# Inverse norms of keys and queries by power operations on GpSimd; the image's gate products on VectorE

## The diff under test

The Newton iteration of VectorE (a guess from the bits of the squared norm, then three steps of three operations: 11 operations in each of three turns) is replaced by one `pow` with exponent -0.5 in each turn, on GpSimd. The products of the image's gates, four operations, go from GpSimd to VectorE; those of the text stay on GpSimd. The gaps of VectorE's chunks are dealt out again: the text's couplings now begin in the first gap of chunk 3, where the text's Newton operations began.

```diff
 # GpSimd
+            def inverse_norms(i, turn):
+                m = TURNS[i][turn]
+                pool.wait_ge(act_lanes, lane_no(i, turn) + 1)
+                pool.tensor_tensor(inv[i][:, m], both_norms(gt[i], STEPS[i])[:, m],
+                                   minus_half[:, 0:1].unsqueeze(2).to_broadcast([P, m.stop - m.start, STEPS[i]]),
+                                   ALU.pow).then_inc(pool_norm, 1)
...
             def query_decays(i):
-                pool.wait_ge(dve_newton, QUERIES_END[i])
+                pool.wait_ge(pool_norm, QUERIES_END[i])
+                pool.wait_ge((dve_gam, pool_gam)[i], C)
...
-            decays(0)
+            inverse_norms(0, 0)
             value_weights(0)
             deviation(0, 1)
             query_products(0)
...
             for part in solve[:POOL_AHEAD]:
                 part()
+            inverse_norms(0, 1)
             query_decays(0)
             queries(0, 0)
-            prepare = [lambda: queries(0, 1), lambda: decays(1), ...
+            prepare = [lambda: queries(0, 1), lambda: inverse_norms(1, 0), lambda: decays(1), ...
-PREPARE_PLAN = (3, 3, 3, 2, 2, 2, 1, 1, 0)
+PREPARE_PLAN = (3, 4, 3, 2, 2, 2, 1, 1, 0)
 # VectorE
-            def inverse_norms(i, turn):
-                newton = [lambda: dve.tensor_tensor(half_step, guess, guess, ALU.mult),
-                          lambda: dve.scalar_tensor_tensor(half_step, half_step, -0.5, n2, ALU.mult, ALU.mult),
-                          lambda: dve.scalar_tensor_tensor(guess, half_step, 1.5, guess, ALU.add, ALU.mult)]
-                runs = [lambda: dve.tensor_scalar(raw, n2.bitcast(I32), 1, None, ALU.logical_shift_right),
-                        lambda: dve.tensor_scalar(guess.bitcast(I32), raw, -1, MAGIC, ALU.mult, ALU.add), *newton * 3]
+            def first_decays():
+                n = CHUNKS[0]
+                alpha = gt[0][:, 0:STEPS[0]].rearrange("p (n c) -> p n c", c=C)
+                dve.wait_ge(act_lanes, lane_no(0, 0) + 1)
+                dve.wait_ge(pool_ones, 1)
+                dve.tensor_copy(gam[0][:, :, 0, 0], alpha[:, :, 0]).then_inc(dve_gam, 1)
+                for c in range(1, C):
+                    dve.wait_ge(dve_gam, c)
+                    dve.tensor_tensor(gam[0][:, :, c, 0:c + 1], gam[0][:, :, c - 1, 0:c + 1],
+                                      alpha[:, :, c:c + 1].to_broadcast([P, n, c + 1]), ALU.mult).then_inc(dve_gam, 1)
...
                 def betas():
-                    dve.wait_ge(dve_newton, KEYS_END[i])
+                    dve.wait_ge(pool_norm, KEYS_END[i])
...
-            keys_norms, queries_norms = inverse_norms(0, 0), inverse_norms(0, 1)
-            for part in (keys_norms[:2] + [lambda: variance(0, 1)] + keys_norms[2:] + [lambda: squared_norms(0, 1)]
-                         + couplings(0)):
+            variance(0, 1)
+            first_decays()
+            squared_norms(0, 1)
+            for part in couplings(0):
                 part()
             for n, part in enumerate(solving(0, 0)):
                 part()
-                queries_norms.pop(0)()
                 if n == 2:
                     gate_logits(1)
-            spread(queries_norms, [(0, 0, 0), (0, 0, 3), (0, 0, 4), (0, 1, 0)])
...
-            parts = inverse_norms(1, 0) + couplings(1) + solving(1, 0)
+            parts = couplings(1) + solving(1, 0)
             spread(parts, free(0, FILL_FROM)[:len(parts)])
```

More of the change, by code:

```diff
@@ L6 @@
 F32 = mybir.dt.float32
-I32 = mybir.dt.int32
 U32 = mybir.dt.uint32
@@ L52 @@
 QK = C * (C + 1) // 2
-MAGIC = 0x5F3759DF
-NEWTON = 2 + 3 * 3
 TURNS = ((slice(0, 1), slice(1, 2)), (slice(0, 2),))
-KEYS_END, QUERIES_END = (NEWTON, 3 * NEWTON), (2 * NEWTON, 3 * NEWTON)
+KEYS_END, QUERIES_END = (1, 3), (2, 3)
 G_KNORM, G_RSTD, G_KK = 2, 3, 4
@@ L213, in fused_block @@
         gt = per_tile("gt", lambda i: [P, columns(G_END, i)])
-        inv, newt = (per_tile(n, lambda i: [P, 2, STEPS[i]]) for n in ("inv", "newt"))
+        inv = per_tile("inv", lambda i: [P, 2, STEPS[i]])
         beta_v = per_tile("beta_v", lambda i: [P, STEPS[i]])
-        bits = per_tile("bits", lambda i: [P, 2, STEPS[i]], I32)
         gam = per_tile("gam", lambda i: [P, CHUNKS[i], C, C + 1])
@@ L306, in fused_block @@
                              "act_sums", "act_t9", "act_hs", "act_h1"))
-        (pool_const, pool_rstd, pool_kkp, pool_qkp, pool_gam, pool_beta, pool_xv, pool_xk, pool_solve, pool_X,
+        (pool_const, pool_ones, pool_norm, pool_rstd, pool_kkp, pool_qkp, pool_gam, pool_beta, pool_xv, pool_xk, pool_solve, pool_X,
          pool_kend, pool_gq, pool_qdec, pool_read, pool_hw) = (
-            sem(n) for n in ("pool_const", "pool_rstd", "pool_kkp", "pool_qkp", "pool_gam", "pool_beta", "pool_xv",
+            sem(n) for n in ("pool_const", "pool_ones", "pool_norm", "pool_rstd", "pool_kkp", "pool_qkp", "pool_gam", "pool_beta", "pool_xv",
                              "pool_xk", "pool_solve", "pool_X", "pool_kend", "pool_gq", "pool_qdec", "pool_read",
                              "pool_hw"))
-        (dve_const, dve_h, dve_xc, dve_vare, dve_x2, dve_kkp, dve_n2, dve_z, dve_newton, dve_beta, dve_gi, dve_bgi,
+        (dve_const, dve_h, dve_xc, dve_vare, dve_x2, dve_kkp, dve_n2, dve_z, dve_gam, dve_beta, dve_gi, dve_bgi,
          dve_first, dve_A, dve_xk, dve_solve, dve_X, dve_PQ, dve_prod, dve_sk, dve_w, dve_terms, dve_S, dve_o,
@@ L315, in fused_block @@
             sem(n) for n in ("dve_const", "dve_h", "dve_xc", "dve_vare", "dve_x2", "dve_kkp", "dve_n2", "dve_z",
-                             "dve_newton", "dve_beta", "dve_gi", "dve_bgi", "dve_first", "dve_A", "dve_xk", "dve_solve",
+                             "dve_gam", "dve_beta", "dve_gi", "dve_bgi", "dve_first", "dve_A", "dve_xk", "dve_solve",
                              "dve_X", "dve_PQ", "dve_prod", "dve_sk", "dve_w", "dve_terms", "dve_S", "dve_o",
@@ L837, in decay @@
                 act.wait_ge(dve_S, g + 1)
-                act.wait_ge(pool_gam, (i + 1) * C)
+                act.wait_ge((dve_gam, pool_gam)[i], C)
                 act.activation(terms[:, :, :, C], S[:, g], ACT.Copy, scale=gam[i][:, c, C - 1, 0:1])\
@@ L939, in _ @@
             pool.wait_ge(pool_const, POOL_CLEARED)
+            for i in range(TILES):
+                pool.memset(gam[i][:].rearrange("p n c m -> p n (c m)")[:, :, 1:C * (C + 1):C + 2], 1.0)\
+                    .then_inc(pool_ones, 1)
+            def inverse_norms(i, turn):
[4 more added lines that the diff above has]
+                                   ALU.pow).then_inc(pool_norm, 1)
             def deviation(phase, i):
@@ L969, in decays @@
                 alpha = gt[i][:, 0:STEPS[i]].rearrange("p (n c) -> p n c", c=C)
-                pool.memset(gam[i][:].rearrange("p n c m -> p n (c m)")[:, :, 1:C * (C + 1):C + 2], 1.0)\
-                    .then_inc(pool_const, 1)
                 pool.wait_ge(act_lanes, lane_no(i, 0) + 1)
-                pool.wait_ge(pool_const, POOL_CLEARED + i + 1)
+                pool.wait_ge(pool_ones, i + 1)
                 pool.tensor_copy(gam[i][:, :, 0, 0], alpha[:, :, 0]).then_inc(pool_gam, 1)
                 for c in range(1, C):
-                    pool.wait_ge(pool_gam, i * C + c)
+                    pool.wait_ge(pool_gam, c)
                     pool.tensor_tensor(gam[i][:, :, c, 0:c + 1], gam[i][:, :, c - 1, 0:c + 1],
@@ L1078, in _ @@
                 part()
+            inverse_norms(0, 1)
             query_decays(0)
             queries(0, 0)
-            prepare = [lambda: queries(0, 1), lambda: decays(1), lambda: value_weights(1), lambda: values(1, 0),
+            prepare = [lambda: queries(0, 1), lambda: inverse_norms(1, 0), lambda: decays(1), lambda: value_weights(1), lambda: values(1, 0),
                        *solve[POOL_AHEAD:], lambda: queries(0, 2), lambda: last_keys(1, 0), lambda: query_decays(1),
@@ L1155, in squared_norms @@
                                   .to_broadcast([H, m.stop - m.start, B, t]), ALU.max).then_inc(dve_n2, 1)
-            def inverse_norms(i, turn):
[L1160 to L1171, removed]
-                newton = [lambda: dve.tensor_tensor(half_step, guess, guess, ALU.mult),
-                          lambda: dve.scalar_tensor_tensor(half_step, half_step, -0.5, n2, ALU.mult, ALU.mult),
-                          lambda: dve.scalar_tensor_tensor(guess, half_step, 1.5, guess, ALU.add, ALU.mult)]
-                runs = [lambda: dve.tensor_scalar(raw, n2.bitcast(I32), 1, None, ALU.logical_shift_right),
-                        lambda: dve.tensor_scalar(guess.bitcast(I32), raw, -1, MAGIC, ALU.mult, ALU.add), *newton * 3]
-                return [step(k, run) for k, run in enumerate(runs)]
+            def first_decays():
[8 more added lines that the diff above has]
+                                      alpha[:, :, c:c + 1].to_broadcast([P, n, c + 1]), ALU.mult).then_inc(dve_gam, 1)
             def by_chunk(ap):
@@ L1195, in decays @@
                 def decays():
```

(2 more changed lines are left out.)

## The program it belongs to

```python
q = _l2norm(qkv[:, :, 0])        # a / max(norm(a), 1e-12), 16 heads of 16
k = _l2norm(qkv[:, :, 1])
alpha = sigmoid(x @ Wg.T + bg);  beta = sigmoid(x @ Wb.T + bb)

def step(S, inp):                # one token after the other
    q_t, k_t, v_t, a_t, b_t = inp
    Sk = einsum('bhij,bhj->bhi', S, k_t)
    S = a * (S - b * Sk[..., :, None] * k_t[..., None, :]) + b * v_t[..., :, None] * k_t[..., None, :]
    o = einsum('bhij,bhj->bhi', S, q_t)
    return S, o
```

## Where the time went without the edit

| | |
|---|---|
| time, median of 3 runs | 162.28 us (162.18 to 164.96) |
| span of the profiled execution, slowest core (core 7) | 160.3 us |
| spans of the 8 cores | 157.4 to 160.3 us |
| VectorE busy | 113.0 us (70%), 257 instructions |
| GpSimd busy | 78.5 us (49%), 126 instructions |
| TensorE matmul busy | 125.7 us (78%), 770 instructions |
| chain that ended last, by engine | PE 36%, DVE 31%, issue 18%, POOL 8%, DMA 5% |

### Profiler output for the unedited kernel

The page is one execution under the profiler, slowest core; times in us unless marked ns, Lnnn a source line. Parts: engine busy times, 40 slices in busy tenths (PEclk is TensorE's granted clock), DMA queues, the critical chain, the costliest instruction groups (busy, mean ns, idle before and its releaser), DMA issues.

```text
span 160.3 us, 2283 instructions; the slowest of 8 cores (157.4 to 160.3 us)
## 1 busy us (share of the span) xinstructions
PE 125.7 (78%) x770; PEld 111.2 (69%) x770; DVE 113.0 (70%) x257; ACT 31.2 (19%) x87; POOL 78.5 (49%) x126
## 2 busy tenths in 40 slices
PE   7198999940858300499999999668799999999993
PEld 7197877820552300498999998668688999989981
DVE  0002319318999999999999999899999991247242
ACT  3000454303111200110310312223210200124100
POOL 7000209009958979998566399963338920010000
PEclk9957999997555555559999999999999999999999
DMA  4970121312301306999810000000140000000000
GB/s 97 244 260 3 24 36 37 84 43 35 81 25 40 77 16 189 298 311 349 370 61 2 4 0 0 0 0 0 34 137 0 0 4 0 1 35 2 4 0 33
DMA packets 9411, 11.78 MB, mean 73 GB/s; under 512 B 6792, under 2 KB 7560, under 8 KB 9016
## 3 DMA queue, kind: packets, MB, share of 16 engines
q1 hardware_dynamic: 8968, 10.28, 21.2%
q10 hardware_dynamic: 432, 1.36, 2.8%
HBM read 10.51 MB, written 1.12 MB: 73 GB/s over the span
## 4 chain that ended last, share of the span: by engine, by line
PE 36%; DVE 31%; issue 18%; POOL 8%; DMA 5%; ACT 1%; DVEq 0%; POOLq 0%
PE bank L428 26%; PE bank L613 6%; DVE prod L1266 5%; DMA patch_room<-w_patch 5%; PE bank L672 4%; DVE terms L1281 4%; DVE sk L1271 4%; DVE S L1287 3%; POOL pool_room L349 2%; DVE W L1274 2%; POOL read L1039 2%; DVE X L356 2%; DVE dve_room L349 2%; DVE newt L1173 2%; POOL qk_prod L955 1%
## 5 line engine op out<-in xcount | busy, mean ns | idle before, releaser
L428 PE MATMUL bank<-read,cst 128*128 128x128 f32 (+1 forms) x120 | 30.0, 431 | 12.7 <-POOL read L1046 12.7
L428 PEld LDWEIGHTS bank<-read,cst 128*128 128x128 f32 x120 | 26.1, 234 | 15.6 <-issue 12.9
L1039 POOL TENSOR_TENSOR read<-S,qdec 128x256 f32<-128x256 f32 x34 | 28.4, 847 | 15.6 <-DVE terms L1281 10.5
L1281 DVE TENSOR_TENSOR terms<-W,kend 128x512 f32<-128x512 f32 x16 | 18.1, 1128 | 0.2
L428 PE MATMUL bank<-head_s,lane_of 48*128 48x198 f32 (+4 forms) x40 | 9.8, 409 | 9.1 <-ACT head_s L829 6.8
L428 PEld LDWEIGHTS bank<-head_s,lane_of 48*128 48x128 f32 x40 | 8.3, 270 | 11.6 <-ACT head_s L829 8.2
L944 POOL TENSOR_TENSOR rstd<-vare,minus_half 72x2 f32<-72x2 f32 (+1 forms) x4 | 2.5, 634 | 26.1 <-DVE vare L1128 26.1
L839 ACT ACTIVATE terms<-S,gam 128x128 f32<-128x128 f32 x16 | 8.5, 530 | 32.4 <-DVE S L1287 32.4
L1266 DVE TENSOR_TENSOR prod<-S,X 128x512 f32<-128x512 f32 x16 | 14.5, 906 | 0.2
L662 PE MATMUL bank<-mean_w 128*128 128x128 f32 x94 | 12.9, 297 | 1.1 <-DVE mean_w L1101 1.1
L662 PEld LDWEIGHTS bank<-mean_w 128*128 128x128 f32 x94 | 12.6, 213 | 1.2 <-DVE mean_w L1101 1.1
(11 more groups left out here) (128 smaller groups left out, 220.8 us busy)
## 6 DMA issues: line engine op xcount, KB each, us to landing
wu<-w_up SPq DMA_DIRECT2D x1, 2048.0 KB, 18.1
wd<-w_down SPq DMA_DIRECT2D x1, 2048.0 KB, 22.3
wo<-w_out SPq DMA_DIRECT2D x1, 1024.0 KB, 13.6
wq_room<-w_qkvg ACTq DMA_DIRECT2D x1, 816.0 KB, 11.3
wq_room<-comb_d SPq DMA_DIRECT2D x1, 648.0 KB, 4.7
wsu<-w_shared_up SPq DMA_DIRECT2D x1, 512.0 KB, 13.5
patch_room<-patches SPq DMA_DIRECT2D x1, 432.0 KB, 7.2
patch_room<-w_patch ACTq DMA_DIRECT2D x1, 384.0 KB, 7.4
```

The source lines that it names most:

```text
L428: mm = pe.matmul(dst, l, r, start=(n == 0), stop=(n == len(pairs) - 1))
L1039: pool.tensor_tensor(read[:, c, rows, :, 0:DH], S[:, g, rows].unsqueeze(2).to_broadcast([P, half, C, DH]), qdec[i][:, c].unsqueeze(1).to_b ...
L1281: dve.tensor_tensor(terms[:, :, :, 0:C], W[i][:, c].unsqueeze(2).to_broadcast(shape), kend[i][:, c].rearrange("p c j -> p j c").unsqueeze( ...
```

## Timing with the edit

Change in run time: +6.9%.

The changed kernel takes 173.15 us (median of 4 runs, 172.84 to 175.16) against 162.23 us (161.74 to 164.96) of the kernel before on the same chip: 1.069 times as long, 95% interval 1.061 to 1.078. It is slower by about 11 us.

A forecast was written before the change was run, and what follows sets the result against it. From 37 us on VectorE's chain of chunks, without idle time, was taken as the bound, as long as GpSimd keeps up. Newton's gain, stands for the powers, 4 to 5 us back and late GpSimd work summed to about 7 us later: 169 us, range 156 to 174.

The forecast's parts named there:

- The price of a column: GpSimd's power: 140 ns a column, from shapes of one and two columns; 5.5 us for 36 columns, 9.4 us for 64.
- Its rival: GpSimd's power: the second column's 140 ns is mostly set-up, a column costs 20 ns or less, both powers about 1 to 2 us.
- The queries' power: Image's queries on GpSimd: starts near 44.5 us; first_q at 50.0 for 46.3, PQ at 50.8 for 49.6; VectorE's gain lost.
- The text's power: On GpSimd, ends near 64 us, gates' products near 66; VectorE asks in chunk 3 and stands some 9 us.
- The image's keys: Their norms cost nothing either way, since VectorE then waits for transfers until about 36 us.
- What came back: VectorE's chunks 4 to 6: fewer fillers give back 4 to 5 us.
- the further wait for GpSimd: VectorE waits again as GpSimd is late with read-outs and the text's second solve; no size of its own given.
- the other side: Strongest way to a faster run: cheap powers, ending near 156.5 us; chance of faster by over 2%: 0.32.
- 6 to 8 us of Newton's operations: VectorE's gain without Newton if powers are cheap: some 4.7 us for the text, some 3 us for the image's queries.

## Afterwards

### Why the prediction was right, and where its sum was off

The forecast was 169 us, 7 us slower, because the powers would take longer on GpSimd than VectorE gains by giving up Newton's iteration; 173.15 us were measured. The main cause of the 11 us is the length of the power on GpSimd: 6.3 us for the image's queries and 10.5 us for the text, about three quarters of it on the path to the end. With all three powers replaced by products of the same shape (0.25 to 0.39 us each) and nothing else altered, the kernel took 160.7 us in place of 173.15 us.

- **The price of a column.** The prediction took 140 ns a column from the difference between a power of one column (564 ns) and one of two (704 ns), and so 5.5 us for 36 columns and 9.4 us for 64. Measured: 6.2 and 10.5 us, 158 ns a column. The extrapolation from two tiny shapes was right in kind and 11% short. Its rival, that the second column's cost was mostly set-up, is refuted by them.
- **The queries' power.** It was to start near 44.5 us, GpSimd's decay factors made from it (`first_q`) to follow at 50.0 us and VectorE's products of them (`PQ`) at 50.8; these came at 49.3 and 50.1. That they came so close is in part luck: the power was 0.8 us longer than forecast but began at 42.98 us, 1.5 us sooner. VectorE stood 4.7 us there, and all that it had gained was lost, as forecast. With that power alone as a product the kernel took 168.3 us: 4.9 us of the loss.
- **The text's power.** Its end was put near 64 us; it came at 63.97, again by an earlier start and a longer power. VectorE stood 7.0 us (9 were forecast). With that power alone as a product: 164.1 us, 9.1 us less.
- **The image's keys** were said to cost nothing, since VectorE then waits for transfers. Their power took 6.1 us, and the first product of the next stage still waited 2.8 us for the values' transfer. Chunk 1 started at 41.8 us with the power and at 41.6 with all three as products (medians of the eight cores: 40.1 and 40.1).
- **What came back: the step that failed.** The prediction gave back 4 to 5 us in chunks 4 to 6, for fewer fillers, let VectorE wait once more for GpSimd's late read-outs and the text's second solve without a size for it, and summed to 7 us of loss; 10.9 were measured. The stand of 9 us and the 1.2 us of `PQ`, less 4 to 5 us, make 5 to 6, so 1 to 2 us of the 7 are that wait. On VectorE 2.4 us did come back (chunk 4 started 9.0 us late, chunk 7 only 6.6), and the further wait for GpSimd did not come. But what came back hardly reached the end. TensorE's sums of the read-outs start when GpSimd has read out chunk 3, and run 25.07 us without a gap to the image's output product. They started 9.95 us late, and that is what arrived at the end. The late read-outs were named in the prediction, but only as a wait of VectorE; it was TensorE that waited.
- **The same step made the other side look too good.** It said that with cheap powers the run would end near 156.5 us, as 6 to 8 us of Newton's operations leave VectorE. With products in their place the kernel took 160.7 us, only 0.5% under the kernel before: VectorE's chunk 9 started 5.1 us sooner, but TensorE's sums only 2.8 us (3.9 and 0.5 us by the medians of the eight cores). When GpSimd did fewer parts for later groups ahead of chunk 3's read-out, and VectorE had the text's couplings in its old gaps, the sums started another 3.1 us sooner and the ratio fell to 0.978.

That VectorE asks for the text's norms early, in chunk 3, is not the cause: with the question moved back to chunk 5 it stood at chunk 6 instead, for GpSimd's solve, and the time fell by 1.4 us only. Nor did the one other place on GpSimd that was tried help: with the text's power behind the read-out of chunk 3 the sums started 11 us sooner, the second sums waited 8.3 us, VectorE stood 8.7 us, and the time was 173.0 us.

The Trainium skill, "GPSIMD Engine Reference", section 4.1, sends elementwise work to VectorE and puts GpSimd at about half its speed for operations with two inputs. For a product these traces are no further apart than that: 64 columns took 0.29 us on GpSimd and at best 0.21 us on VectorE (Newton's own product). A power is far dearer than a product. The 33 Newton operations were 11.7 us of VectorE in all, by the busy times of their groups in the kernel before (6.0 for the steps of 36 columns, 4.2 for those of 64, 1.5 for the guesses), and the three powers took GpSimd 22.9 us. By the Trainium skill, "GPSIMD Engine Reference", section 3.1, about 2.6 cycles an element at 1.2 GHz, 64 columns would be some 0.14 us and the start of the operation, an estimate for a product; the product of 64 columns took 0.29 us here, the power 10.52 us, 36 times as long.

### What to carry to other kernels

An operation's name says nothing of its length: before work moves to another engine, price it per column from two shapes of the same operation in the trace, and multiply. An engine that is busy for half of the span may have no idle time in the stretch where the work lands: GpSimd was 49% busy before, but with the powers its busy tenths are all nines from 34 to 90 us, and the text's 10 us found no idle time in either of the two places that were tried. And before a gain on one engine is added up, look for the second chain beside it: here, with the powers as products, TensorE's gapless list behind one read-out started 2.8 us sooner where VectorE had gained 5.1.

### What the runs showed of the hardware

A power on GpSimd did not hinder VectorE. In the changed kernel, while the power of 64 columns ran from 53.45 to 63.97 us, VectorE's terms took 1.02 us and its prod 0.69 us, both with two inputs in SBUF. With GpSimd idle beside them they took as long: a prod at 122.94 us 0.69 us, terms at 120.32 us 1.02 us. Beside GpSimd's products a prod of the kernel before took 1.23 us (at 60.12 us). The Trainium skill, "SBUF — State Buffer", section "SBUF: two separate sides", says that a VectorE operation with two SBUF inputs and a GpSimd operation that reads SBUF share an exclusive port pair, held for the whole instruction, the other one fully blocked. For a power of 10.5 us these rows say otherwise, and the measurement decides.

With dense products the blocking does show. The rows of the changed kernel, 110 to 114 us:

```profile
110.71 1.41 POOL L1045 TENSOR_TENSOR read<-S,qdec 128x256 f32<-128x256 f32 x2
...
110.79 3.11 DVE L1261 TENSOR_TENSOR prod<-S,X 128x512 f32<-128x512 f32 x1
...
112.08 0.41 POOL L1052 TENSOR_TENSOR read<-W,PQ 128x128 f32<-128x128 f32 x1
112.45 0.90 POOL L1021 TENSOR_TENSOR qdec<-qin,first_q 128x320 f32<-128x320 f32 x1
113.82 0.45 DVE L1140 TENSOR_TENSOR x<-xc,rstd_all 128x288 f32<-128x288 f32 x1
```

Four operations of GpSimd ran back to back, the read-outs at 0.7 us each as with nothing beside them, and the prod that began beside them took 3.11 us in place of 0.69. The same two lines of the kernel before, in chunk 12:

```profile
101.00 1.17 DVE L1266 TENSOR_TENSOR prod<-S,X 128x512 f32<-128x512 f32 x1
```

```profile
101.51 2.16 POOL L1039 TENSOR_TENSOR read<-S,qdec 128x256 f32<-128x256 f32 x2
```

Here the prod began first and took 1.17 us, and GpSimd's two read-outs took 2.16 us in place of 1.41. So who is held up most changed with who started first: GpSimd's read-out in the changed kernel, VectorE's prod in the kernel before.

This belongs to the order of the change and not to the powers, nor to chance. The prod of chunk 12 took 3.1 us on all eight cores of the changed kernel, and again on all eight with the three powers as products:

```profile
98.07 3.11 DVE L1264 TENSOR_TENSOR prod<-S,X 128x512 f32<-128x512 f32 x1
```

On all eight cores of the kernel before, and of both kernels with the text's power or product behind the read-out of chunk 3, it took 1.2 us. It is no visible part of the 11 us: from TensorE's output product of the image to its first router product behind these tokens (`wr,x`) the changed kernel took 12.7 to 13.0 us, the kernel before 11.7 to 15.3 us.
